# TensorE's order inside a step of a graph network's edge loop: first layer before features

## The chip, the cores and the metric

The kernel runs on one core of one Trainium2 chip. The metric is the device time of one execution in microseconds (us); smaller is better. Beside the time there is one profiled execution, recorded by the hardware profiler, with its own time.

## The reference

A graph of 6250 nodes (64 numbers each) and 200,000 edges, sorted by one end. Each node is layer-normed and passed through a relu; then, for each edge, the vectors of its two ends are joined and put through two small two-layer networks with leaky relus, a gate and a message, with four heads. The messages, weighted by exp(gate) and a number of the far node, are summed over the edges of each node, divided by the sum of the weights, averaged over heads and added to the input:

```
h = relu(layernorm(x))
e = concat(h[row], h[col])                      # 200000 x 128
g1 = lrelu(e @ gate_w1[h].T); alpha = lrelu(g1 @ gate_w2[h].T)
m1 = lrelu(e @ msg_w1[h].T);  beta  = lrelu(m1 @ msg_w2[h].T)
a = node_vec[col] * exp(alpha)
out[h] = segment_sum(a / segment_sum(a, row)[row] * beta, row)
result = x + mean over the 4 heads of out
```

## The kernel before, in words

The kernel first sorts the edges (transposes on TensorE, minima and maxima on VectorE), which takes about the first 400 us, and then goes through the edges in 830 groups (`RUN`) of 256, each group as two tiles of 128. The groups are the loop of which nearly the whole time is made. Each engine has its own program with a function `step(i, u)` for group g; six steps are unrolled in a hardware loop, the first six and the last eight groups stand ahead of it and behind it. The engines are tied by counting semaphores alone, so each engine's order of work is what its `step` says.

The work on one group, in the order of the data:

- SyncE (SP), `load` (L366 to L371), copies the block of source nodes (`hblk`) and the places of the edges (`place_bc`) into one of six slots; GpSimd (POOL), `gather` (L436), gathers the far nodes (`rows`) into one of six slots. Both take a slot once the features of the group six before are made (semaphore `s_x`) and other readers are done.
- VectorE (DVE), `compare` (L921), makes the selection matrix `pick` from the places, two buffers.
- TensorE, `features` (L1112, L1114): one matmul of 256 columns and two of 128 make the 128 x 512 features in `ps_x` or `ps_e` (two buffers) and raise `s_x`.
- ScalarE (ACT), `copy_feat` (L564, L567): one copy of 128x512 and two of 64x256 bring them to `feat` (three buffers), `s_feat`.
- TensorE, `layer1` (L1125 to L1127): 18 matmuls of 256 columns in three chunks c = 0, 1, 2 of six, one PSUM bank `ps_a[c]` each, single. Chunk c waits until VectorE has read that bank for the group before (`s_hid`), and raises `s_l1`.
- ScalarE, `relu` (L560), one for each chunk: `hid_hi`; then VectorE, `relu_low` (L927), one for each chunk: `hid_lo`, which also reads the bank and so frees it.
- TensorE, `layer2` (L1144, L1152, L1133 to L1135): six matmuls of 260 columns, eight of 4 and 24 of 64 into `ps_b`, single; it waits for `s_beta` of the group before. ScalarE then makes `scaled` (L602) and VectorE `beta` (`leaky`, L970).
- ScalarE `exponentials` (L581), VectorE `weights` (L945), GpSimd `weigh` (L443), ScalarE `high` (L575), VectorE `low` (L954) and `leaving` (L961) make the weighted messages, TensorE `segment` (L1171, L1172) sums them by node into `ps_s`, and VectorE `add_up` (L938) adds that to the sums.

The orders of a step for group g:

- TensorE: features(g+2), layer1(g+1), layer2(g), segment(g-2).
- ScalarE: relu(g+1, 0), high(g-2), exponentials(g-1), copy_feat(g+2), relu(g+1, 1), relu(g+1, 2), scaled(g).
- VectorE: leaky(g-1), compare(g+3), add_up(g-3), low(g-2), weights(g-1), leaving(g-1), relu_low(g+1, 0), relu_low(g+1, 1), relu_low(g+1, 2).
- GpSimd: gather(g+5), the indices of group g+6 (L427), weigh(g).

Of the kernel before, what the change touches and what calls it, by code (L numbers as in the profile page):

```python
# [43 lines left out]
def gnn_preln_kernel(nc, x, src, dst, node_vec, gate_w1, gate_w2, msg_w1, msg_w2, out):  # L44
# [13 lines left out]
    RUN = (E + BLOCKS * (GROUP - 1)) // GROUP  # L58
# [24 lines left out]
    with ExitStack() as ctx:  # L83
# [220 lines left out]
        def index(i, u):  # L304
            return i * SLOTS + u

        def fixed(g):
            return isinstance(g, int)
# [736 lines left out]
        def _(pe):  # L1045
# [60 lines left out]
            def features(g, i, u):  # L1106

                pe.wait_ge(s_pick, g + 1)
                pe.wait_ge(s_rows[u], (i + 1) * 32)
                if not (fixed(g) and g < 2):  # L1110
                    pe.wait_ge(s_feat, g - 1)
                pe.matmul(ps_f[u % 2][:, 0, :], hblk[:, u, :].bitcast(F16), pick[:, u % 2, :], start=True, stop=True)  # L1112
                for t in range(TILES):
                    last = pe.matmul(ps_f[u % 2][:, 1, t * P:(t + 1) * P], rows[:, u, t, 0:D].bitcast(F16), ident_h[:, :],  # L1114
                                     start=True, stop=True)
                last.then_inc(s_x, 1)

            def layer1(g, f):
                pe.wait_ge(s_feat, g + 1)
                for c in range(PAIRS):  # L1120
                    if not (fixed(g) and g < 1):
                        pe.wait_ge(s_hid, g * PAIRS + (c - PAIRS + 1))
                    for k in range(2):
                        o = ps_a[c][:, k, :]
                        pe.matmul(o, w1_src[:, 2 * c + k, :], feat[:, f, 0, :], start=True, stop=False)  # L1125
                        pe.matmul(o, w1_dst[:, 2 * c + k, :], feat[:, f, 1, :], start=False, stop=False)  # L1126
                        last = pe.matmul(o, w1_lo[:, 2 * c + k, :], feat[:, f, 2, :], start=False, stop=True)  # L1127
                    last.then_inc(s_l1, 1)
# [8 lines left out]
            def layer2(g, s, f):  # L1137
                if not (fixed(g) and g < 1):
                    pe.wait_ge(s_beta, g)
                for t in range(TILES):  # L1140
                    o = ps_b[:, t, 0:VALS + HEADS]
                    cols = slice(t * P, (t + 1) * P)
                    for part, w in enumerate((lin_src, lin_dst, lin_lo)):
                        pe.matmul(o, feat[:, f, part, cols], w[:, :], start=(part == 0), stop=False,  # L1144
                                  skip_group_check=True)
                pe.wait_ge(s_hid, g * PAIRS + 1)
                for t in range(TILES):
                    cols = slice(t * P, (t + 1) * P)
                    for k in range(2):
                        w = w2_hi[:, VALS + k * HEADS:VALS + (k + 1) * HEADS]  # L1150
                        for x in (hid_hi, hid_lo):
                            pe.matmul(ps_b[:, t, VALS:VALS + HEADS], x[:, s, 0, k, cols], w, start=False, stop=False,  # L1152
                                      skip_group_check=True)
                for h in range(HEADS):
                    if h % 2 == 0:
                        pe.wait_ge(s_hid, g * PAIRS + (h // 2 + 2))
                    for t in range(TILES):
                        cols = slice(t * P, (t + 1) * P)
                        last = split(ps_b[:, t, h * D:(h + 1) * D], hid_hi[:, s, 1 + h // 2, h % 2, cols],
                                     hid_lo[:, s, 1 + h // 2, h % 2, cols], (w2_hi, w2_lo), h * D, (h + 1) * D,  # L1160
                                     stop=(h == HEADS - 1))
                last.then_inc(s_l2, 1)

            def segment(g, s):

                pe.wait_ge(s_leave, g + 1)
                pe.wait_ge(s_vals, g + 1)
                if not (fixed(g) and g < 1):
                    pe.wait_ge(s_acc, g)
                for t in range(TILES):  # L1170
                    pe.matmul(ps_s[:, :], leave[:, s, t, :], vals_hi[:, s, t, :], start=(t == 0), stop=False)  # L1171
                    last = pe.matmul(ps_s[:, :], leave[:, s, t, :], vals_lo[:, s, t, :],  # L1172
                                     start=False, stop=(t == TILES - 1))
                last.then_inc(s_seg, 1)

            def step(i, u):

                g = index(i, u)
                if not (fixed(g) and g + 2 >= RUN):
                    features(g + 2, i + (u + 2) // SLOTS, (u + 2) % SLOTS)  # L1180
                if not (fixed(g) and g + 1 >= RUN):
                    layer1(g + 1, (u + 1) % 3)
                layer2(g, u % 2, u % 3)
                if not (fixed(g) and g < 2):
                    segment(g - 2, u % 2)
# [5 lines left out]
            for g in HEAD:  # L1191
                step(g // SLOTS, g % SLOTS)
            with pe.Fori(1, LOOPS) as i:
                for u in range(SLOTS):
                    step(i, u)
            for g in TAIL:
                step(g // SLOTS, g % SLOTS)
# [28 lines left out]
```

## Time and profile before

| | us |
|---|---|
| median of three runs | 4062.99 (4062.77 to 4063.01) |
| profiled execution, its own time | 4063.09 |
| its span, from the first to the last instruction | 4061.3 |
| busy in the span: TensorE matmul | 3678.8 |
| busy: TensorE weight load | 3379.6 |
| busy: VectorE | 3823.0 |
| busy: ScalarE | 3537.8 |
| busy: GpSimd | 3016.5 |

The page names engines as PE (TensorE matmul), PEld (its weight load), DVE (VectorE), ACT (ScalarE), POOL (GpSimd) and SP (SyncE). Busy shares are over the whole span, of which the first tenth is the sort, where TensorE has little to do. "L1125" is a line of the kernel. An instruction's row gives its start in us from the first instruction, its duration, and in square brackets the idle time of the engine before it and what ended it. Matmuls are pipelined: each lasts longer than the distance to the next one, so that distance, not the duration, is what one costs TensorE.

### The profile page before, as it was taken

The numbers are of one execution on the slowest core, as the hardware profiler recorded it, in microseconds if no ns is written. First come the engines' busy times: TensorE is split into PE (matmuls) and PEld (weight loads), VectorE is DVE, ScalarE is ACT, GpSimd is POOL, SyncE is SP. The second block draws the span as 40 slices with busy tenths as digits, with TensorE's granted clock in tenths as the row PEclk, the third lists the DMA queues.
The fourth block names the chain that finished last, engine by engine and source line by source line (L and its number), as shares of the span: only waits on it lengthen the run. The fifth ranks groups of instructions, "written<-read, shape, count | busy, mean of one in ns | idle before, by whom it ended". The sixth has DMA issues, their size and how long they took to land.

```text
span 4061.3 us, 165448 instructions
## 1 busy us (share of the span) xinstructions
PE 3678.8 (91%) x52605; PEld 3379.6 (83%) x52605; DVE 3823.0 (94%) x8135; ACT 3537.8 (87%) x7957; POOL 3016.5 (74%) x3336
## 2 busy tenths in 40 slices
PE   1211999999999999999999999999999999999996
PEld 0211899999999999999999999999999999999995
DVE  8999899999999999999999999999999999999998
ACT  8432899999999999999999999999999999999996
POOL 0000788888888888888888888888888888888884
PEclk9555999999999999999999999999999999999998
DMA  1030222222222222222222222222222222222232
GB/s 38 0 30 9 47 38 38 39 37 38 38 38 38 37 38 38 38 38 38 39 38 38 38 38 38 37 38 38 38 38 37 39 38 38 38 38 39 38 38 30
DMA packets 323696, 147.04 MB, mean 36 GB/s; under 512 B 187338, under 2 KB 296851, under 8 KB 323667
## 3 DMA queue, kind: packets, MB, share of 16 engines
q0 software_dynamic: 53120, 55.35, 11.8%
q1 hardware_dynamic: 270226, 91.36, 10.5%
q8 instruction: 12, 0.20, 0.0%
q14 instruction: 18, 0.14, 0.0%
q10 hardware_dynamic: 320, 0.00, 0.0%
HBM read 140.59 MB, written 5.33 MB: 36 GB/s over the span
## 4 chain that ended last, share of the span: by engine, by line
PE 90%; DVE 7%; ACT 2%; issue 0%; DMA 0%; SPq 0%; POOL 0%; POOLq 0%; DVEq 0%; ACTq 0%
PE ps_b L1144 14%; PE ps_a L1125 13%; PE ps_a L1126 13%; PE ps_a L1127 13%; PE ps_s L1171 7%; PE ps_b L1133 5%; PE ps_s L1172 5%; PE ps_b L1135 5%; PE ps_b L1134 5%; PE ps_b L1152 4%; DVE key L699 3%; DVE key L700 3%; PE ps_e L1112 1%; PE ps_x L1112 1%; PE ps_e L1114 1%; PE ps_x L1114 1%
## 5 line engine op out<-in xcount | busy, mean ns | idle before, releaser
L436 POOL DMA_INDIRECT rows<-node_d,idx x1660 | 1631.4, 983 | 402.8 <-issue 395.0
L927 DVE SCALAR_TENSOR_TENSOR hid_lo<-ps_a,hid_hi 128x512 f16<-128x512 f32 x2490 | 1634.8, 685 | 151.9 <-ACT hid_hi L560 151.9
L560 ACT ACTIVATE hid_hi<-ps_a 128x512 f16<-128x512 f32 x2490 | 1396.9, 595 | 252.7 <-PE ps_a L1127 231.3
L1125 PE MATMUL ps_a<-feat,w_src 128*128 128x256 f16 x4980 | 1358.6, 273 | 0.9 <-DVE hid_lo L927 0.4
L1126 PE MATMUL ps_a<-feat,w_dst 128*128 128x256 f16 x4980 | 1358.6, 273 | 0.0
L1127 PE MATMUL ps_a<-feat,w_lo 128*128 128x256 f16 x4980 | 1358.5, 273 | 0.0
L443 POOL TENSOR_TENSOR vals<-beta,vals 128x512 f32<-128x512 f32 x830 | 956.3, 1152 | 204.3 <-DVE vals L945 117.0
L427 POOL COPY idx<-sdst 128x2 int32 (+1 forms) x830 | 424.9, 512 | 357.0 <-DVE sdst L910 352.7
L1135 PE MATMUL ps_b<-w_hi,hid_lo 128*128 128x64 f16 x6640 | 666.8, 193 | 0.0
L1134 PE MATMUL ps_b<-w_lo,hid_hi 128*128 128x64 f16 x6640 | 666.1, 193 | 0.0
L1133 PE MATMUL ps_b<-w_hi,hid_hi 128*128 128x64 f16 x6640 | 665.5, 192 | 0.0
L1135 PEld LDWEIGHTS ps_b<-w_hi,hid_lo 128*128 128x128 f16 x6640 | 587.3, 98 | 0.0
L1134 PEld LDWEIGHTS ps_b<-w_lo,hid_hi 128*128 128x128 f16 x6640 | 586.6, 98 | 0.0
L954 DVE TENSOR_TENSOR vals_lo<-vals,vals_hi 128x524 fp32r<-128x524 f32 x830 | 579.5, 698 | 6.5 <-ACT vals_hi L575 6.2
L1133 PEld LDWEIGHTS ps_b<-w_hi,hid_hi 128*128 128x128 f16 x6640 | 583.1, 98 | 0.0
L970 DVE TENSOR_TENSOR beta<-ps_b,scaled 128x520 f32<-128x520 f32 x830 | 572.9, 690 | 1.1 <-ACT scaled L602 1.1
L1127 PEld LDWEIGHTS ps_a<-feat,w_lo 128*128 128x128 f16 x4980 | 487.7, 98 | 56.8
L575 ACT ACTIVATE vals_hi<-vals 128x524 fp32r<-128x524 f32 x830 | 524.1, 631 | 6.3 <-POOL vals L443 6.3
L1125 PEld LDWEIGHTS ps_a<-feat,w_src 128*128 128x128 f16 x4980 | 487.7, 98 | 49.3 <-DVE hid_lo L927 0.9
L1126 PEld LDWEIGHTS ps_a<-feat,w_dst 128*128 128x128 f16 x4980 | 487.7, 98 | 47.3
L1171 PE MATMUL ps_s<-vals_hi,leave 128*128 128x262 f32 x1660 | 508.5, 326 | 7.7 <-DVE vals_lo L954 5.1
L602 ACT ACTIVATE scaled<-ps_b 128x520 f32<-128x520 f32 x830 | 506.7, 610 | 2.2 <-PE ps_b L1135 2.1
(198 smaller groups left out, 7868.8 us busy)
## 6 DMA issues: line engine op xcount, KB each, us to landing
place_bc<-place_d SPq DMA_DIRECT2D x830, 64.0 KB
rows<-node_d,idx POOLq DMA_INDIRECT x1660
hblk<-hsrc_d SPq DMA_DIRECT2D x830, 32.0 KB
node_d<-node SPq DMA_DIRECT2D x1, 1625.0 KB, 21.0
hsrc_d<-node SPq DMA_DIRECT2D x2, 800.0 KB, 20.8
out_dram<-xc SPq DMA_DIRECT2D x1, 1024.0 KB
splace<-in_src_dram SPq DMA_DIRECT2D x1, 768.0 KB
sdst<-in_dst_dram SPq DMA_DIRECT2D x1, 768.0 KB
```

Of the source, the lines that this page charges most:

```text
L436: pool.indirect_dma_start(out=rows[:, u, t, :], out_offset=None, in_=node_d, in_offset=bass.IndirectOffsetOnAxis(ap=idx[:, u, t:t + 1], ax ...
L443: pool.tensor_tensor(vals[:, s, :, 0:VALS].rearrange("p t (h d) -> p t h d", d=D), beta[:, s, :, 0:VALS].rearrange("p t (h d) -> p t h d", ...
L560: act.activation(hid_hi[:, s, c, :, :], ps_a[c][:, :, :], ACT.Relu).then_inc(s_hids, 1)
L927: dve.scalar_tensor_tensor(hid_lo[:, s, c, :, :].rearrange("p a g -> p (a g)"), ps_a_flat[c], 0.0, hid_hi[:, s, c, :, :].rearrange("p a g ...
L954: dve.tensor_tensor(vals_lo[:, s, :, :], vals[:, s, :, :], vals_hi[:, s, :, :].bitcast(F32), ALU.subtract).then_inc(s_vals, 1)
L1125: pe.matmul(o, w1_src[:, 2 * c + k, :], feat[:, f, 0, :], start=True, stop=False)
L1126: pe.matmul(o, w1_dst[:, 2 * c + k, :], feat[:, f, 1, :], start=False, stop=False)
L1127: last = pe.matmul(o, w1_lo[:, 2 * c + k, :], feat[:, f, 2, :], start=False, stop=True)
L1133: pe.matmul(o, x_hi, hi[:, a:b], start=False, stop=False, skip_group_check=True)
L1134: pe.matmul(o, x_hi, lo[:, a:b], start=False, stop=False, skip_group_check=True)
L1135: return pe.matmul(o, x_lo, hi[:, a:b], start=False, stop=stop, skip_group_check=True)
L1171: pe.matmul(ps_s[:, :], leave[:, s, t, :], vals_hi[:, s, t, :], start=(t == 0), stop=False)
```

## The change

In TensorE's `step` the block with `features(g + 2, ...)` and the block with `layer1(g + 1, ...)` change places. Nothing else is changed: the prologue (features 0 and 1, layer1 of group 0), all conditions, the arguments, the semaphores, the buffers and the other engines' programs stay as they are.

```
             def step(i, u):

                 g = index(i, u)
+                if not (fixed(g) and g + 1 >= RUN):
+                    layer1(g + 1, (u + 1) % 3)
                 if not (fixed(g) and g + 2 >= RUN):
                     features(g + 2, i + (u + 2) // SLOTS, (u + 2) % SLOTS)
-                if not (fixed(g) and g + 1 >= RUN):
-                    layer1(g + 1, (u + 1) % 3)
                 layer2(g, u % 2, u % 3)
                 if not (fixed(g) and g < 2):
                     segment(g - 2, u % 2)
```

TensorE's order of a step is then layer1(g+1), features(g+2), layer2(g), segment(g-2).

## Rows read from the trace of the kernel before

**Rows 1.** The page, part 1, busy us by engine, and part 4, the chain by engine
```profile
PE 3678.8 (91%) x52605; PEld 3379.6 (83%) x52605; DVE 3823.0 (94%) x8135; ACT 3537.8 (87%) x7957; POOL 3016.5 (74%) x3336
...
PE 90%; DVE 7%; ACT 2%; issue 0%; DMA 0%; SPq 0%; POOL 0%; POOLq 0%; DVEq 0%; ACTq 0%
```

**Rows 2.** Windows: stretch, its length, PE, PEld, DVE, ACT, POOL busy, granted clock, DMA, GB/s
```profile
414.34:416.66 2.32, 2.32 (x13) 1.60 (x13) 0.49 (x2) 1.83 (x4) 1.81 (x2) 0.50 0.45 86
...
436.00:4009.00 3573.00, 3573.00 (x51904) 3290.56 (x51902) 3398.83 (x7415) 3313.17 (x7415) 2987.20 (x3292) 1.00 0.23 38
```

**Rows 3.** Waits from 436 to 4010 us: who for whom, us in total, times, longest
```profile
ACT hid_hi L560 <- PE ps_a L1127: 229.7, 820, 0.8
DVE hid_lo L927 <- ACT hid_hi L560: 148.0, 687, 0.2
```

**Rows 4.** The chain in order of time, features of the same buffer six groups apart
```profile
2001.33 0.12 PE ps_x L1112
...
2027.35 0.12 PE ps_x L1112
```

**Rows 5.** Timeline, TensorE, one step in the middle of the loop
```profile
2001.17 0.28 PE L1112 MATMUL ps_x<-pick,hblk 128*128 128x256 f16 x1
...
2001.40 0.27 PE L1125 MATMUL ps_a<-feat,w_src 128*128 128x256 f16 x1
...
2002.06 0.27 PE L1125 MATMUL ps_a<-feat,w_src 128*128 128x256 f16 x1
...
2003.37 0.27 PE L1144 MATMUL ps_b<-lin_src,feat 128*128 128x260 f16 x1
```

**Rows 6.** Timeline, ScalarE, the same step
```profile
2001.37 0.61 ACT L602 ACTIVATE scaled<-ps_b 128x520 f32<-128x520 f32 x1
2002.26 0.60 ACT L560 ACTIVATE hid_hi<-ps_a 128x512 f16<-128x512 f32 x1 [0.27 <-PE ps_a L1127]
...
2003.47 0.58 ACT L564 ACTIVATE feat<-ps_x 128x512 f16<-128x512 f32 x1
...
2004.73 1.09 ACT L560 ACTIVATE hid_hi<-ps_a 128x512 f16<-128x512 f32 x2
```

**Rows 7.** Timeline, VectorE, the end of the same step and the next one's first
```profile
2005.36 1.29 DVE L927 SCALAR_TENSOR_TENSOR hid_lo<-ps_a,hid_hi 128x512 f16<-128x512 f32 x2 [0.23 <-ACT hid_hi L560]
2006.57 0.69 DVE L970 TENSOR_TENSOR beta<-ps_b,scaled 128x520 f32<-128x520 f32 x1
```

**Rows 8.** Timeline, the loop's start: features(1) and the copy that waits for them
```profile
413.96 0.42 PE L1114 MATMUL ps_e<-ident_h,rows 128*128 128x128 f16 x2
...
414.42 0.60 ACT L564 ACTIVATE feat<-ps_e 128x512 f16<-128x512 f32 x1
```

**Rows 9.** Timeline, TensorE: features(2) behind layer1(0), then layer1(1) to layer2(0)
```profile
417.46 0.27 PE L1112 MATMUL ps_x<-pick,hblk 128*128 128x256 f16 x1
417.57 0.28 PE L1114 MATMUL ps_x<-ident_h,rows 128*128 128x128 f16 x2
417.68 0.27 PE L1125 MATMUL ps_a<-feat,w_src 128*128 128x256 f16 x1
...
418.39 0.28 PE L1125 MATMUL ps_a<-feat,w_src 128*128 128x256 f16 x1
...
419.71 0.27 PE L1144 MATMUL ps_b<-lin_src,feat 128*128 128x260 f16 x1
```

**Rows 10.** Timeline, VectorE and TensorE's weight load: the wait inside layer1(1)
```profile
417.64 1.35 DVE L927 SCALAR_TENSOR_TENSOR hid_lo<-ps_a,hid_hi 128x512 f16<-128x512 f32 x2 [0.48 <-ACT hid_hi L560]
...
418.38 0.10 PEld L1125 LDWEIGHTS ps_a<-feat,w_src 128*128 128x128 f16 x1 [0.16 <-DVE hid_lo L927]
```

**Rows 11.** Timeline, the last step but one, which has no features: layer1(829), chunks 0 and 1
```profile
4013.24 1.29 DVE L927 SCALAR_TENSOR_TENSOR hid_lo<-ps_a,hid_hi 128x512 f16<-128x512 f32 x2 [0.23 <-ACT hid_hi L560]
...
4013.99 0.10 PEld L1125 LDWEIGHTS ps_a<-feat,w_src 128*128 128x128 f16 x1
...
4014.05 0.27 PE L1125 MATMUL ps_a<-feat,w_src 128*128 128x256 f16 x1
```

More of the change, by code:

```diff
@@ L1178, in step @@
                 g = index(i, u)
+                if not (fixed(g) and g + 1 >= RUN):
+                    layer1(g + 1, (u + 1) % 3)
                 if not (fixed(g) and g + 2 >= RUN):
                     features(g + 2, i + (u + 2) // SLOTS, (u + 2) % SLOTS)
-                if not (fixed(g) and g + 1 >= RUN):
-                    layer1(g + 1, (u + 1) % 3)
                 layer2(g, u % 2, u % 3)
```

## The prediction, made before the changed kernel was run

> **What bounds the kernel now.** I read the page first: TensorE is busy 91% of the span, VectorE 94%, and the chain that ended last lies on TensorE for 90% [rows 1]. Shares of the whole span mix the sort with the edge loop, so next come the windows: from 436 to 4009 us TensorE is busy 3573.00 of 3573.00 us at the full granted clock, VectorE 3399, ScalarE 3313, GpSimd 2987 [rows 2]. The reader is to see that in nine tenths of the time TensorE has no gap at all. The list of waits agrees: in that stretch there is no wait of TensorE; ScalarE waits 820 times for the first chunk of layer1 (0.28 us each) and VectorE 687 times for ScalarE's second `relu` (0.22 us each) [rows 3]. The period follows from the chain: 2027.35 - 2001.33 = 26.02 us for six groups, 4.337 us a group [rows 4]; 3573 / 4.337 = 824 periods.
>
> So nothing can be gained by shortening another engine's work, and a mere reordering removes no matmul. What can change is whether TensorE stays free of gaps. That is a question of the loops of dependence that close in one step, and of their length against 4.337 us.
>
> **The change part by part.**
>
> What it removes and adds: no instruction of any engine. Three matmuls of features, 0.23 us of TensorE's time (2001.40 - 2001.17, [rows 5]), go from before layer1 to behind it. There they take 417.68 - 417.46 = 0.22 us [rows 9]. I cost that difference at nothing; it is one unit of rounding, at most 0.01 x 824 = 8 us of gain.
>
> What it moves, counted from the start of a step (2001.17 now):
> - layer1 starts at 0 and not at 0.23. Its chunk 1 is wanted at 0.66 and not at 0.89 (2002.06 - 2001.17) [rows 5].
> - features starts at 1.97 (the length of layer1, 2003.37 - 2001.40, [rows 5]) and not at 0. layer2 and segment keep their places.
>
> Who hangs on features? ScalarE's `copy_feat`. It starts at 2003.47 - 2001.17 = 2.30 now, long after features ended, because ScalarE comes to it only then [rows 6]. In the new order its data come later: features lasts 0.39 from first start to last end (417.57 + 0.28 - 417.46, [rows 9]), and ScalarE answers such an end in 0.04 (413.96 + 0.42 = 414.38, copy at 414.42, [rows 8]). So `copy_feat` can start at 1.97 + 0.39 + 0.04 = 2.40. ScalarE itself would be ready at about 2.07: its first `relu` waits 0.27 for chunk 0 [rows 6], which now ends 0.23 earlier, and everything up to the copy follows back to back. So ScalarE's wait moves from its first `relu` to the copy, and the copy and all behind it, the second and third `relu` and `scaled`, come 0.10 later than now.
>
> Who hangs on those? The second `relu` releases VectorE's second `relu_low`, and that frees bank 1 for chunk 1 of the next group's layer1. Now: `relu_low` at 2005.36 [rows 7], TensorE can start 0.75 after such a start (417.64 to 418.39, [rows 9, 10]), so at 2006.11; wanted at 2002.06 + 4.337 = 2006.40. There are 0.29 us in hand. The change takes 0.23 of it on one side and 0.10 on the other: 0.04 too little in every step. A check: the last step but one has no features, so there layer1 already begins 0.23 earlier in its step; the weight load of chunk 1 is let go at 4013.99 and its matmul is due at 4014.05 [rows 11], so 0.06 in hand before the copy's delay.
>
> The new order closes this into a loop of one step: features(g+2), copy_feat(g+2), relu(g+1, 1), relu_low(g+1, 1), chunks 1 and 2 of layer1(g+2), features(g+3). In the old order the way from there back to features goes on over layer2, segment and a second step, and two periods of room cover it. Its length now, start to start:
> - chunks 1 and 2, twelve matmuls after such a wait: 419.71 - 418.39 = 1.32 [rows 9] (1.31 without a wait, 2003.37 - 2002.06, [rows 5])
> - features: 0.39 [rows 9], and to ScalarE 0.04 [rows 8]
> - copy_feat to the second relu: 2004.73 - 2003.47 = 1.26 [rows 6], plus 0.01, since a copy that had to wait lasted 0.60 and not 0.58 [rows 6, 8]
> - relu to relu_low: 2005.36 - 2004.73 = 0.63 [rows 6, 7]
> - relu_low to chunk 1: 0.75 [rows 9, 10]
>
> Sum 4.40 us. The other way, from the room in hand, gives 4.337 + 0.04 + 0.01 = 4.387. All terms are rounded to 0.01, so I take 4.39: TensorE, which issues without a gap today, waits about 0.05 us before chunk 1 in each step. The terms' bounds make it 4.36 to 4.42.
>
> Is a later wait longer? Chunk 2 needs the third `relu_low`, which starts 0.6 after the second (half of the 1.29 for two, [rows 7]), while TensorE takes 0.66 for chunk 1: no further wait. layer2 waits for `beta`: 2006.57 + 0.69 + 0.06 = 2007.32 [rows 7], wanted at 2003.37 + 4.337 = 2007.71 [rows 5], 0.39 in hand, of which 0.10 goes. feat for layer1(g+1): the copies end before the second `relu` starts, at 2.40 + 1.27 = 3.67 of a step of 4.39: 0.7 in hand. SyncE's loads and GpSimd's gathers are released by `s_x` about 2 us later, but both fill slots six groups ahead, and are read three and more steps (13 us) later; GpSimd works 2987 of 3573 us [rows 2]. VectorE's compare waits for features of the step before: they end at 2.36 - 4.39 = -2.0, it runs after the start of its step. These I cost at nothing; without that cover the SyncE loads would be the first to show.
>
> Sum: 824 periods x (4.39 - 4.337) = 44 us. The head (up to 436 us) has long idle times of all engines and the sort is untouched; the end of the loop runs through the same last groups. I give both nothing, with 1 us either way. The profiled execution took 4063.09 us, 1.8 us more than its span, and the median is 4062.99, so I add to the median: 4107 us.
>
> A rule of the Trainium skill speaks for a greater loss: "TensorE: Matmul & The Clock Gate", section "A second HAM failure mode: psum-queue depth-cycling", tells of a kernel whose matmul groups were parted by short idle times, and in which the clock went back and forth between its levels. By that rule the sum would be the third rival's below. The trace has a full clock where TensorE has no gap at all, so no row here tests it.
>
> **The rivals.**
>
> First, the other side: not slower. If the loop is really shorter than 4.337 us, TensorE stays the bound, and the time is 4055 to 4063 (with the 0.01 for each features). It decides at one point: the sum of the six terms must be smaller by 0.06. For it: the margin is small against a sum of six differences, and ScalarE and VectorE have 0.2 to 0.3 us of idle time in each step [rows 3]. Against it: that idle time lies ahead of instructions that wait for data on this very loop, and rows 11 show 0.06 in hand without the copy's delay. Chance 11%.
>
> Second, a greater loss by the same loop: the three hardware loops of TensorE, ScalarE and VectorE turn every six steps, and what an engine loses there is hidden by room today (VectorE's 0.23 before `relu_low`, [rows 7]). On a loop without room it would show: 0.2 us at 137 turns is 27 us, 4134; 0.1 us in each step (a weight load of 0.10, [rows 10], that a wait uncovers) is 82 us, 4189. Against it: after the wait at 418.38 the matmul began 0.01 later [rows 9, 10], so the weight load was not paid. Chance 15%.
>
> That the change doesn't do what it says I rule out: TensorE's matmuls follow the program's order in every row.
>
> **How the numbers follow.** The forecast has the remaining 72%, with a range of its own from 4.36 to 4.42, that is 4082 to 4131. The range given, 4076 to 4145, leaves out the first rival (11%), half of the second (7%) and the third (2%). A measurement of this kernel tells 0.2% from no change, 8 us. Slower by more: forecast, second and third, less a sliver, 88%. Within it: two thirds of the first rival and that sliver, 9%. Faster: 3%.
>
> **What would show it.** After, the list of waits should have TensorE (its weight load, L1125) waiting for `hid_lo` L927 some 800 times; ScalarE's wait for `ps_a` L1127 before its first `relu` should be much shorter, 0.1 or less, and in its place a wait of `copy_feat` (L564) for features (L1114) of about 0.3 should stand in nearly every step. The chain should no longer be TensorE alone, but go in each step through L564, L567, L560, L927 and chunks 1 and 2. Period 4.39. I am wrong if TensorE has no gaps in the loop (first rival), if its wait is for `beta` or `feat` and not for `hid_lo`, if the gaps are above 0.1 us, or if the granted clock is under 1.00 there.

## The result

| | before | after |
|---|---|---|
| median of the runs, us | 4063.00 (4 runs, 4062.77 to 4063.38) | 4109.73 (4 runs, 4109.40 to 4111.08) |
| ratio to before, 95% interval | | 1.0116 (1.0098 to 1.0133) |
| span of the profiled execution, us | 4061.3 | 4107.6 |
| us from one group's features to the next | 4.337 | 4.392 |

The changed kernel is 46.7 us, 1.2%, slower; 4107 had been forecast. In the profile after, the page looks almost like the one of before [rows 1]: TensorE has 91% of the span and 90% of the chain in both. ScalarE's share of the chain is 3% and not 2%, and its busy time has gone up by 71 us though its instructions are the same: each step is longer, and its idle time in one is not. Part 1, busy us by engine, and part 4, the chain by engine:

```profile
PE 3725.7 (91%) x52605; PEld 3290.8 (80%) x52605; DVE 3818.8 (93%) x8135; ACT 3608.9 (88%) x7957; POOL 2983.7 (73%) x3336
...
PE 90%; DVE 7%; ACT 3%; issue 0%; DMA 0%; POOL 0%; POOLq 0%; DVEq 0%; SPq 0%; ACTq 0%
```

The window over the loop still says that TensorE is busy all the time, at the full clock, as in [rows 2] (columns as there):

```profile
436.00:4057.00 3621.00, 3621.00 (x51924) 3203.62 (x51923) 3397.46 (x7418) 3385.92 (x7418) 2955.04 (x3293) 1.00 0.19 37
```

That is a trap of this view. A matmul's row lasts 0.27 us while the next one normally starts 0.11 later, so a gap of 0.05 in the starts never uncovers an idle moment. The column that does move is the weight load's, 3203.62 of 3621.00 us where it was 3290.56 of 3573.00 (88% and 92%). What TensorE waits for stands in the waits of the loop (436 to 4055 us), beside [rows 3]:

```profile
DVE hid_lo L927 <- ACT hid_hi L560: 189.0, 685, 0.3
PEld ps_a L1125 <- DVE hid_lo L927: 133.0, 819, 0.2
ACT feat L564 <- PE ps_e L1114: 108.2, 412, 1.1
ACT feat L564 <- PE ps_x L1114: 96.6, 412, 0.3
...
ACT hid_hi L560 <- PE ps_a L1127: 0.4, 1, 0.4
```

The reader is to see two moves. ScalarE's 820 waits before its first `relu` are gone but for one, and 824 waits of `copy_feat` for features stand in their place, 0.25 us each. And TensorE's weight load of chunk 1 waits 819 times for `hid_lo`, which it never did in the loop of the kernel before. Its 133.0 us, 0.16 each, are not the loss: they are idle time of the weight-load rows, and a weight load normally starts one matmul distance, 0.11, ahead of its matmul (2004.67 for the one at 2004.78). This one starts with its matmul, at 2004.94 (timeline, TensorE's weight load; the matmuls follow below):

```profile
2004.67 0.10 PEld L1127 LDWEIGHTS ps_a<-feat,w_lo 128*128 128x128 f16 x1
2004.94 0.10 PEld L1125 LDWEIGHTS ps_a<-feat,w_src 128*128 128x128 f16 x1 [0.17 <-DVE hid_lo L927]
2004.95 0.10 PEld L1126 LDWEIGHTS ps_a<-feat,w_dst 128*128 128x128 f16 x1
```

The loss is read from the matmuls' starts (timeline, TensorE: a step's first matmul, its features, chunk 1 of the next step, the next features and those of six groups later; compare [rows 5]):

```profile
1999.83 0.28 PE L1125 MATMUL ps_a<-feat,w_src 128*128 128x256 f16 x1
...
2001.87 0.27 PE L1112 MATMUL ps_e<-pick,hblk 128*128 128x256 f16 x1
...
2004.67 0.27 PE L1126 MATMUL ps_a<-feat,w_dst 128*128 128x256 f16 x1
2004.78 0.27 PE L1127 MATMUL ps_a<-feat,w_lo 128*128 128x256 f16 x1
2004.94 0.28 PE L1125 MATMUL ps_a<-feat,w_src 128*128 128x256 f16 x1
...
2006.26 0.27 PE L1112 MATMUL ps_x<-pick,hblk 128*128 128x256 f16 x1
...
2028.22 0.27 PE L1112 MATMUL ps_e<-pick,hblk 128*128 128x256 f16 x1
```

From 2004.67 to 2004.78 is the usual 0.11; from 2004.78 to the first matmul of chunk 1 it is 0.16. The period is (2028.22 - 2001.87) / 6 = 4.392 us. 824 periods of 0.055 more are 45 us of the 46.3 by which the span grew; the rest, about 1 us, lies in the head and the tail.

The other links of the loop in the same step, first ScalarE's timeline (compare [rows 6]):

```profile
2000.69 0.60 ACT L560 ACTIVATE hid_hi<-ps_a 128x512 f16<-128x512 f32 x1
...
2001.73 0.30 ACT L581 ACTIVATE expa<-beta,power 128x8 f32<-128x8 f32 x1
2002.29 0.60 ACT L564 ACTIVATE feat<-ps_e 128x512 f16<-128x512 f32 x1 [0.26 <-PE ps_e L1114]
2002.78 0.76 ACT L567 ACTIVATE feat<-ps_e 64x256 f16<-64x256 f32 x2
2003.56 1.09 ACT L560 ACTIVATE hid_hi<-ps_a 128x512 f16<-128x512 f32 x2
```

and VectorE's (compare [rows 7]):

```profile
2004.19 1.29 DVE L927 SCALAR_TENSOR_TENSOR hid_lo<-ps_a,hid_hi 128x512 f16<-128x512 f32 x2 [0.29 <-ACT hid_hi L560]
```

Read as a chain: features 2001.87, copy 2002.29 (0.42), second `relu` 2003.56 (1.27), `relu_low` 2004.19 (0.63), chunk 1 2004.94 (0.75), features 2006.26 (1.32). 0.42 + 1.27 + 0.63 + 0.75 + 1.32 = 4.39: the loop closes on the period with nothing left over.

### The profile page after: what moved, and what is told of

Read it like the earlier page. It is cut to its first block, busy times and chain, and to the rows that moved or that the text cites. A ratio compares the mean times of both kernels' runs of the same rounds, so it can differ in the third digit from the quotient of the medians.

```text
span 4107.6 us, 165448 instructions
## 1 busy us (share of the span) xinstructions
PE 3725.7 (91%) x52605; PEld 3290.8 (80%) x52605; DVE 3818.8 (93%) x8135; ACT 3608.9 (88%) x7957; POOL 2983.7 (73%) x3336
## 4 chain that ended last, share of the span: by engine, by line
PE 90%; DVE 7%; ACT 3%; issue 0%; DMA 0%; POOL 0%; POOLq 0%; DVEq 0%; SPq 0%; ACTq 0%
PE ps_a L1125 15%; PE ps_b L1144 13%; PE ps_a L1126 13%; PE ps_a L1127 13%; PE ps_s L1171 7%; PE ps_b L1133 5%; PE ps_s L1172 5%; PE ps_b L1134 5%; PE ps_b L1135 5%; PE ps_b L1152 4%; DVE key L699 3%; DVE key L700 3%; PE ps_x L1114 1%; PE ps_e L1114 1%; PE ps_x L1112 1%; PE ps_e L1112 1%
## 5 line engine op out<-in xcount | busy, mean ns | idle before, releaser
L1125 PE MATMUL ps_a<-feat,w_src 128*128 128x256 f16 x4980 | 1376.2, 276 | 1.7 <-DVE hid_lo L927 1.5
L427 POOL COPY idx<-sdst 128x2 int32 (+1 forms) x830 | 390.1, 470 | 357.3 <-DVE sdst L910 352.7
```

## The experiments

The theory: one loop, features, copy_feat, relu 1, relu_low 1, chunks 1 and 2 of the next layer1, features, is closed by the new order and is longer than TensorE's own work. (relu 1 and relu_low 1 are the second ones of a step, those of chunk 1.) The rivals: the order costs something by itself (1), ScalarE's later copy or `scaled` makes `feat` or `beta` late (2), the slots come free later (3), ScalarE's load as such bounds (4).

**Features inside layer1.** In the changed kernel `layer1` calls the features of group g+2 from its own loop, ahead of chunk 2 or ahead of chunk 1; `step` hands them to it as `between` and no longer has them behind it:

```
-            def layer1(g, f):
+            def layer1(g, f, between=None):
                 pe.wait_ge(s_feat, g + 1)
                 for c in range(PAIRS):
+                    if c == 2 and between is not None:      # 1 in the second kernel
+                        between()
...
```

> Changed kernel, but with features(g+2) between chunk 1 and chunk 2 of layer1(g+1), so layer1 still begins the step and chunk 1 is still wanted 0.23 us earlier than in the kernel before. Theory (the loop features, copy_feat, relu 1, relu_low 1, chunks 1 and 2, features): the loop is shorter by chunk 2 (0.65 us), 3.74 us, and no longer binds; ScalarE reaches the copy at about 2.07 of the step, after features' end at 1.31 + 0.39 + 0.04 = 1.74, so 0.28 us are in hand again; period 4.33 to 4.337, time 4055 to 4063 us. Rival 1 (the loss is the order in itself: layer1 ahead of features makes bank 1 wanted earlier, or TensorE pays for the switch between them): it stays at 4095 to 4110 us.

> As the one with features before chunk 2, but before chunk 1. Theory: the loop of one step no longer closes over features at all; period 4.33 to 4.337, time 4055 to 4063 us, the same as before chunk 2. Rival 1 (a cost of the switch inside TensorE's stream, or of layer1 beginning the step): 4095 to 4110 us, or a time that grows with each place that features moves back.

Measured: 4058.76 us ahead of chunk 2, ratio to the kernel before 0.9989 (0.9979 to 0.9998), and 4059.66 us ahead of chunk 1, 0.9990 (0.9981 to 1.0000). Layer1 opens the step in both, chunk 1's bank is wanted as early as in the changed kernel in the first, and the loss is gone. So layer1 at the head of a step costs nothing by itself. What is left of rival 1, features between layer1 and layer2, is kept in the kernel with ScalarE's order changed, below. The waits of the kernel with features ahead of chunk 2 (500 to 4000 us) are those of the kernel before, with none of TensorE's:

```profile
ACT hid_hi L560 <- PE ps_a L1129: 220.2, 808, 0.3
DVE hid_lo L927 <- ACT hid_hi L560: 144.1, 673, 0.2
```

By its timeline of TensorE the period is (2026.53 - 2000.54) / 6 = 4.332 us:

```profile
2000.54 0.27 PE L1112 MATMUL ps_x<-pick,hblk 128*128 128x256 f16 x1
...
2026.53 0.27 PE L1112 MATMUL ps_x<-pick,hblk 128*128 128x256 f16 x1
```

**Features behind layer2.** `layer2(g, ...)` goes ahead of the features in the changed kernel's step:

```
                 if not (fixed(g) and g + 1 >= RUN):
                     layer1(g + 1, (u + 1) % 3)
+                layer2(g, u % 2, u % 3)
                 if not (fixed(g) and g + 2 >= RUN):
                     features(g + 2, i + (u + 2) // SLOTS, (u + 2) % SLOTS)
-                layer2(g, u % 2, u % 3)
```

> Changed kernel with features(g+2) moved once more, behind layer2(g). Theory: layer2 (1.56 us from its first matmul to segment's, in the trace after) now lies inside the loop of one step, which becomes 4.392 + 1.56 = 5.95 us; 824 periods, 4110 + 1285 = about 5395 us, with TensorE waiting some 1.6 us for hid_lo L927 in each step, and the granted clock at 1.00 or not: that is open. Rival 1 (order in itself): about 4110 to 4120. Rival 2 (gaps lower the clock): clock under 1.00 and over 5450 us.

Measured: one run, 5402.59 us, 7 us off the forecast of about 5395. TensorE waits in each step, before chunk 0 for `feat` and before chunk 1 for `hid_lo`; the first of the two had not been expected. Timeline, TensorE:

```profile
2001.86 0.27 PE L1112 MATMUL ps_e<-pick,hblk 128*128 128x256 f16 x1
...
2003.66 0.28 PE L1125 MATMUL ps_a<-feat,w_src 128*128 128x256 f16 x1 [0.88 <-ACT feat L567]
...
2004.93 0.28 PE L1125 MATMUL ps_a<-feat,w_src 128*128 128x256 f16 x1 [0.45 <-DVE hid_lo L927]
...
2007.81 0.27 PE L1112 MATMUL ps_x<-pick,hblk 128*128 128x256 f16 x1
```

and the window over the loop (columns as in [rows 2]):

```profile
500.00:5300.00 4800.00, 3736.78 (x50747) 3107.76 (x50744) 3313.25 (x7249) 3304.67 (x7252) 2672.20 (x3224) 1.00 0.15 28
```

The period is 5.95 us (2007.81 - 2001.86). A wait stands before chunk 0 too, but the loop through `hid_lo` still ends last: from features at 2001.86 to chunk 1 at 2004.93 it is 3.07 us, as in the changed kernel (0.42 + 1.27 + 0.63 + 0.75). And the granted clock is 1.00, though TensorE has no work for a fifth of the time (3736.78 of 4800 busy), in two gaps a step (0.88 and 0.45).

**ScalarE's order.** The changed kernel, with `relu(g+1, 1)` moved ahead of `copy_feat(g+2)`:

```
+                if more:
+                    relu(g + 1, 1 - s, 1)
                 if not (fixed(g) and g + 2 >= RUN):
                     copy_feat(g + 2, s, (u + 2) % 3)
                 if more:
-                    relu(g + 1, 1 - s, 1)
                     relu(g + 1, 1 - s, 2)
```

> The changed kernel's TensorE order, with ScalarE's step reordered: relu(g+1, 1) ahead of copy_feat(g+2) instead of behind it. Theory: chunk 1's bank no longer waits for features; the loop goes over the third relu and chunk 2 alone and is 4.392 - 0.65 (chunk 1 out) = 3.74 us, under 4.337; TensorE is free of waits: 4055 to 4063 us. Rival 2 (the loss comes from ScalarE's copy being late for feat or from scaled being late for layer2): the copy is even later here by 0.2 to 0.5 us, so 4110 us or more.

Measured: 4059.20 us, 0.9990 (0.9980 to 1.0000). TensorE's order is that of the changed kernel, and only ScalarE's program differs. The time is that of the kernel before or a little less, so what was left of rival 1 falls. The copy comes even later after layer1's first matmul than in the changed kernel, 2006.45 - 2003.89 = 2.56 us where it was 2.46, and it costs nothing (timelines, TensorE and ScalarE):

```profile
2003.89 0.28 PE L1126 MATMUL ps_a<-feat,w_src 128*128 128x256 f16 x1
...
2005.97 0.58 ACT L560 ACTIVATE hid_hi<-ps_a 128x512 f16<-128x512 f32 x1
2006.45 0.59 ACT L564 ACTIVATE feat<-ps_e 128x512 f16<-128x512 f32 x1
```

That is rival 2 for the copy. For `scaled` it falls by the waits of the changed kernel, in which TensorE never waits for `beta`. It is the second `relu` standing behind the copy that carries the delay.

**Later slots.** In the kernel before, order untouched:

```
-                    sp.wait_ge(s_x, g - SLOTS + 1)
-                    sp.wait_ge(s_pick, g - SLOTS + 1)
+                    sp.wait_ge(s_x, g - SLOTS + 2)
+                    sp.wait_ge(s_pick, g - SLOTS + 2)
...
-                    pool.wait_ge(s_x, g - (SLOTS - 1))
+                    pool.wait_ge(s_x, g - (SLOTS - 2))
```

> The kernel before, its order untouched, but SyncE's loads and GpSimd's gathers wait for features (and SyncE's for pick) of one group later than they need, so their slots come free one whole period (4.3 us) later, twice what the change does to them. Theory: nothing, 4063 us within 8: slots are six deep. Rival 3 (the loss comes from features' later release of the slots): slower, by 23 us or more.

Measured: 4063.50 us, 1.0000 (0.9990 to 1.0010). SyncE's loads do hang on features, 820 times in its queue's waits:

```profile
SPq L370 <- PE ps_x L1114: 1042.1, 410, 3.5
SPq L370 <- PE ps_e L1114: 980.0, 410, 3.9
```

They start a whole period later and cost nothing, so rival 3 falls for them. For GpSimd's gathers the edit moves nothing, and they are not tested by it. gather(g+5) now asks for features(g), but it stands behind weigh(g-1), which needs layer2(g-1), and TensorE makes features(g) a step before that. This holds in the changed order too, and no wait of a gather for features is in the waits of the loop of the kernel before, of this one or of the changed kernel.

**A dose on ScalarE, in both orders.** A copy to a spare tile behind the first copy of `copy_feat`, 64x32 or 64x256:

```
                 act.activation(feat[:, f, 0:2, :], ps_f[s][:, :, :], ACT.Copy)
+                act.activation(spare[0:D, s, :], ps_f[s][0:D, 0, 0:32], ACT.Copy)     # or all 256
```

> The kernel before with one more small ScalarE copy (64x32, to a spare tile) inside copy_feat, about 0.2 us of ScalarE's time in each step. Theory: the room of 0.29 us that the old order has takes it: 4063 us within 8. Its use is the pair with the next kernel. Rival 4 (ScalarE's load as such bounds): it slows by some part of 0.2 us a step, up to 165 us.

> The same extra ScalarE copy in the changed kernel. Theory: it lies inside the loop that sets the period, so its whole start-to-start cost shows in every step: 824 times about 0.2 us (0.19 to 0.23), 4110 + 165 = 4275 us (4266 to 4300), while the kernel before pays nothing for it. Rival (the 0.05 us is a fixed cost on TensorE, with ScalarE's room untouched): 4110 to 4120 us.

> The kernel before with an extra 64x256 ScalarE copy (to a spare tile) in copy_feat, 0.39 us from start to start by the two such copies of a step (0.76 us for both, 0.37 for one). Theory: the small extra copy was hidden by the room of ScalarE (0.27 to 0.29 us a step); this one is larger than the room, so only the excess shows, 0.39 - 0.28 = 0.11 us a step: 4063 + 824 x 0.11 = 4154 us (4135 to 4165). Rival 4 (ScalarE's load as such counts): the whole 0.39, 4385 us.

> The same 64x256 extra copy in the changed kernel. Theory: it lies inside the loop of one step that already sets the period, so all of it shows: 4.392 + 0.39 = 4.78 us, 4109.7 + 824 x 0.39 = 4431 us (4415 to 4440). Rival (the loop is a story, and ScalarE's total load of about 4.46 us a step is what counts once it passes 4.39): 4163 us, the same as in the kernel before.

| extra copy | kernel before, us (ratio, interval) | changed kernel, us (ratio to before, interval) |
|---|---|---|
| none | 4063.00 | 4109.73 (1.0116) |
| 64x32 | 4060.39 (0.9992, 0.9983 to 1.0002) | 4178.62 (1.0284, 1.0267 to 1.0301) |
| 64x256 | 4066.08 (1.0006, 0.9996 to 1.0015) | 4332.27 (1.0662, 1.0644 to 1.0679) |

The kind is as the theory says: next to nothing in one order, the whole price in every step in the other. The sizes were wrong, and three of the four forecasts missed (4275, 4154 and 4431 us). The step that failed is the price of the copy: I took 0.2 and 0.39 us, and the rows show 0.08 and 0.26 from its start to the next one. Timeline, ScalarE, of the changed kernel with the small copy:

```profile
2001.16 0.60 ACT L565 ACTIVATE feat<-ps_x 128x512 f16<-128x512 f32 x1 [0.26 <-PE ps_x L1116]
2001.65 0.18 ACT L566 ACTIVATE spare<-ps_x 64x32 f16<-64x32 f32 x1
2001.73 0.76 ACT L569 ACTIVATE feat<-ps_x 64x256 f16<-64x256 f32 x2
...
2005.63 0.60 ACT L565 ACTIVATE feat<-ps_e 128x512 f16<-128x512 f32 x1 [0.26 <-PE ps_e L1116]
```

and with the large one:

```profile
2004.13 0.60 ACT L565 ACTIVATE feat<-ps_e 128x512 f16<-128x512 f32 x1 [0.26 <-PE ps_e L1116]
2004.63 0.36 ACT L566 ACTIVATE spare<-ps_e 64x256 f16<-64x256 f32 x1
2004.89 0.76 ACT L569 ACTIVATE feat<-ps_e 64x256 f16<-64x256 f32 x2
...
2008.80 0.60 ACT L565 ACTIVATE feat<-ps_x 128x512 f16<-128x512 f32 x1 [0.26 <-PE ps_x L1116]
```

From the first copy of `copy_feat` to the pair of 64x256 it is 0.49 us in the changed kernel (2002.78 - 2002.29), 0.57 with the small copy and 0.76 with the large one: 0.08 and 0.27 more. The changed kernel pays that in full: 824 x 0.08 = 66 us against 68.9 measured, 824 x 0.27 = 222 against 222.5. ScalarE waits 0.26 for features in each of the three kernels, however much it has to do: that is what a loop does, and a load would have eaten the wait. In the kernel before, the same instructions use up the idle time of ScalarE. Against the runs of the kernel before beside them (4063.59 and 4063.71) the small one is 3.2 us faster and the large one 2.4 us slower, with a ratio of 1 inside both intervals; in the waits of the one with the large copy (436 to 4010 us) ScalarE's 820 waits for chunk 0 [rows 3] are down to one:

```profile
DVE hid_lo L929 <- ACT hid_hi L561: 151.9, 681, 0.5
...
ACT hid_hi L561 <- PE ps_a L1129: 0.9, 1, 0.9
```

So the old order had room for about 0.27 us, and no more on ScalarE. Rival 4 falls: the same load gives 4066 in one order and 4332 in the other.

**Both cures together**, features ahead of chunk 2 and `relu` 1 ahead of the copy:

> Features between chunks 1 and 2 of layer1, and ScalarE's relu 1 ahead of copy_feat: both cures of the loop at once. Theory: each alone already left TensorE without a wait (period 4.332 us), so both together bring nothing more: 4059 us within 3. Rival 5 (some unseen wait of TensorE is left in the two single cures): below 4055 us.

Measured: 4058.88 us, 0.9988 (0.9978 to 0.9997). No gain over either alone. TensorE's own stream is the bound again in all three kernels.

## Why the prediction was right, point by point

- What bounds: TensorE without a gap, 4.337 us a group. The later loads and the extra copies, which cost the kernel before next to nothing, showed that SyncE's loads and ScalarE have room there; VectorE and GpSimd were not loaded in any run.
- No instruction is added. A gain of up to 0.01 us a step from the other place of features, 8 us in all, had been allowed for; the three cured kernels have a period of 4.332, 0.005 less, 4 us in all. Whether the place gives it is open (last section). In the changed kernel it couldn't show, since there the loop sets the period: against the 4.332 of the kernel with the same order of TensorE and only ScalarE's changed, the wait costs 0.060 us a step.
- ScalarE's copy at 2.40 of the step: it starts at 2002.29 - 1999.83 = 2.46 after layer1's first matmul, of which 0.05 is the new wait in chunk 1, so 2.41. Its wait was put at 0.33 and the rows give 0.25; I had counted from the moment when ScalarE could have started, the view counts from the end of `exponentials`, 0.30 long here where the distance to the next start was 0.19 in the kernel before (timeline, ScalarE; then the copy at 2003.47, [rows 6]):

```profile
2003.28 0.29 ACT L581 ACTIVATE expa<-beta,power 128x8 f32<-128x8 f32 x1
```

- 0.29 us in hand, 0.23 and 0.10 taken: the dose on the kernel before puts the room at about 0.27, and chunk 1 is 0.05 to 0.06 late.
- The loop of 4.39: 4.392. The five distances read after (0.42, 1.27, 0.63, 0.75, 1.32) are the six terms that were taken from rows of before, features' 0.39 and the answer's 0.04 together now 0.42. The mechanism was worked out, but that the time came within 3 us is in part luck: the sum of the terms was 4.40 and the room gave 4.387, and a unit of 0.01 us is 8 us here. By 4.40 the forecast would have been 4115.
- No further wait at chunk 2, `beta` or `feat`: the waits of after have none. That SyncE's later loads cost nothing was tried with twice the delay; GpSimd's gathers come too late in their own program to be held by features in either order.
- 824 x 0.053 = 44 us: 45 by the period, and 1 more at the ends.
- What would show it: the wait for `hid_lo` some 800 times (819), ScalarE's wait for chunk 0 gone, `copy_feat` waiting in each step, the clock at 1.00, all there. One sign missed: I said that the chain would go through ScalarE and VectorE in each step. It stays on TensorE for 90%, with ScalarE at 3% and not 2%. I also named TensorE without gaps as a sign of being wrong, and in the window TensorE is busy 3621.00 of 3621.00. Both views rest on the rows' durations, which cover the gap; the list of waits names it, and the distance between starts gives its size.
- The rivals: the first (not slower) failed at its point, the sum was not smaller by 0.06. The second, extra losses at the loop's turns or a weight load paid after the wait, is not in the rows: chunk 1's weight load and matmul start together at 2004.94, and 824 equal periods give all but 1 us. The third, a falling clock, did not come: the granted clock stayed at 1.00 with 0.05 us a step, and also with gaps of 0.88 and 0.45 us in each step of 5.95. The Trainium skill ("TensorE: Matmul & The Clock Gate", section "A second HAM failure mode: psum-queue depth-cycling") tells of a kernel in which short idle times between groups of matmuls made the clock go back and forth between its levels. This case's traces don't agree, and for this kernel the measurements decide.

## What to carry to other kernels

Before two blocks of a saturated engine change places, write down for each moved block the way back to it: who reads its result, what stands behind that reader in the same queue, and which buffer of the saturated engine that frees. If this way closes in one step, add its start-to-start distances and compare with the period; here a margin of about 0.27 us turned into -0.05 with no instruction changed. The cure can be in the other engine's order: an instruction that frees a buffer shouldn't stand behind one that waits for late data.

## What was not expected

- A gap of 0.05 us in each of 824 steps leaves the busy time of TensorE at 100% and the chain on TensorE.
- On ScalarE a 64x32 copy lasts 0.18 us by its row but costs 0.08 from start to start, and a 64x256 one 0.36 and 0.26. Two copies of 64x256 that bring the two halves of `feat` take 0.76 together, so there the second starts 0.39 after the first. Why those are further apart was not tried.
- The order with features ahead of chunk 2 beats both kernels, the one before by 4.5 us (0.1%, with the interval just short of 1); most of it, 0.005 x 824 = 4 us, is its shorter period. That it comes from the order is not shown: the kernel before with the small extra copy, whose TensorE order is untouched, was faster too, by 3.2 us, though its interval ends just above 1 (0.9983 to 1.0002). What gives these thousandths was not tried.
